# A two-block image network: second stage re-ordered, column pairs in the second convolution, tables by hand

### What is the reference?

```python
# x: 4 images of 64 x 64 positions, 96 channels
# block 1, on group-normed x
xi, z = split(x @ Win.T)                             # 192 channels each
xs = silu(dwconv3x3(xi))                             # 192 x 4096
dts, Bs, Cs = split(x_proj_w @ xs)                   # 12, 1, 1 rows
delta = softplus(dt_w @ dts + dt_b)
h[t] = exp(-delta[t]) * h[t-1] + delta[t]*Bs[t]*xs[t]  # scan over 4096 positions
hf = sum(alpha[i] * dwconv3x3(h, dilation=1, 3, 5))  # edge padding: 25 distinct taps
y = layernorm(hf * Cs + xs * Ds) * silu(z) @ Wout.T
# block 2, on the group-normed sum of x and y
z, xBCdt = split(u @ W_in)                           # 192, 326 channels
xBCdt = silu(dwconv3x3(xBCdt))
dt = softplus(dt + dt_bias)                          # 4 directions x 6 heads
out = ssd(x, dt, A, B, C)                            # rows, columns, and both reversed
g = out * silu(z)
return x + y + rmsnorm(g) @ W_out
```

### What does the change do?

Stage B becomes one stream of 24 chunks: softplus and scan run three chunks ahead, and their steps stand between the taps of an earlier chunk. TensorE takes 13 or 14 of the 25 taps (8 in the first chunk), and the state's projections become split F32R products with one row stack. VectorE's first tap adds TensorE's sum; most of softplus moves to ScalarE. Stage D's convolution works on column pairs: pair_inputs on GpSimd forms four combinations of each pair of columns with its neighbours, pair_weights four combinations of the three column taps; four products of 512 pairs stand for 1,024 positions, and VectorE puts the two columns together out of them. In stage E the softplus polynomial of degree eleven becomes t times five shifted squares (ScalarE makes the squares, VectorE one step for each); the transposes move in between the state steps, and ScalarE issues the staging transfers. ScalarE's tables are loaded by hand in every stage; in B, C, E and F it is one for logarithm and exponential together. In the diff, lines that are only indices, loads and semaphore names are left out.

```diff
-PE_TAPS = 10
+PE_TAPS = 14
...
+def softplus_squares():
+
+    import numpy as np
+    coeffs = np.array(softplus_poly())
+    roots = [z for z in np.roots(coeffs) if z.imag > 0]
+    assert 2 * len(roots) == len(coeffs) - 1
+    c = float(coeffs[0]) ** (1 / len(roots))
+    return [(c ** 0.5, -c ** 0.5 * float(z.real), c * float(z.imag) ** 2) for z in sorted(roots, key=lambda z: z.real)]
...
+        def pe_count(i):
+            return PE_TAPS - 6 if i == 0 else PE_TAPS - 1 + (i % 2 or i >= N - 2)
+
+        def dve_taps(i):
+            return taps[:len(taps) - pe_count(i)]
+
+        def pe_taps(i):
+            return [(n, taps[len(taps) - 1 - n]) for n in range(pe_count(i))]
...
+                def front(f):
+                    u, g, k, c = place(f)
+                    if f < CUTS:
+                        pe.wait_ge(cut, f + 1)
+                    if f >= 1:
+                        pe.wait_ge(bs_ready, f)
+                    rows(R[1], sel[:, 0, :], k, c, b_ps)
+                    if f >= 1:
+                        pe.wait_ge(x_ready, f)
+                    if f > AHEAD + 1:
+                        pe.wait_ge(cs_ready, f - AHEAD - 1)
+                    rows(R[0], dtw[:, g, :], k, c, dt_ps)
+
+                def conv(i, q):
+                    u, g, k, c = place(i)
+                    if q == 0:
+                        pe.wait_ge(padded, halo(i))
+                        pe.wait_ge(diags, g + 1)
+                        if i >= 2:
+                            pe.wait_ge(merged, i - 1)
+                    for m, col in pe_taps(i):
+                        last = pe.matmul(V[i % 2][:, q * BLK:(q + 1) * BLK], diag[:, g, m, :],
+                                         window(k, col, c * CROWS + q * ROWS, ROWS), start=(m == 0), stop=(m == pe_count(i) - 1))
+                    if q == CH // BLK - 1:
+                        last.then_inc(conv_ps, 1)
+
+                def back(i):
+                    u, g, k, c = place(i)
+                    if i >= 1:
+                        pe.wait_ge(cs_ready, i)
+                    pe.wait_ge(x_ready, min(i + AHEAD + 2, N))
+                    rows(R[0], sel[:, 1, :], k, c, c_ps)
+
+                for f in range(AHEAD):
+                    front(f)
+                conv(0, 0)
+                front(AHEAD)
+                conv(0, 1)
+                for i in range(N):
+                    if i + AHEAD + 1 < N:
+                        front(i + AHEAD + 1)
+                    if i + 1 < N:
+                        conv(i + 1, 0)
+                    back(i)
+                    if i + 1 < N:
+                        conv(i + 1, 1)
 
...
+                def logs(f):
+                    u, g, k, c = place(f)
+                    act.wait_ge(b_ps, f + 1)
+                    if f >= 2:
+                        act.wait_ge(scanned, f - 1)
+                    act.activation(bs[f % 2][:], R[1][:], ACT.Copy).then_inc(bs_ready, 1)
+                    act.wait_ge(dt_ps, f + 1)
+                    if f >= 1:
+                        act.wait_ge(de_ready, f)
+                    act.activation(x[:], R[0][:], ACT.Identity, bias=wv[:, g, 27:28]).then_inc(x_ready, 1)
+                    act.wait_ge(x_ready, f + 1)
+                    aown.up(act.activation(te[:], x[:], ACT.Relu, bias=top[:], scale=-1.0))
+                    aown.settle(act)
+                    aown.up(act.activation(te[:], te[:], ACT.Exp, bias=top[:], scale=-1.0))
+                    aown.settle(act)
+                    aown.up(act.activation(w1[:], te[:], ACT.Copy, bias=1.0))
+                    aown.settle(act)
+                    if f >= 1:
+                        act.wait_ge(du_ready, f)
+                        act.wait_ge(da_ready, f)
+                    act.activation(ln[:], w1[:], ACT.Ln).then_inc(ln_ready, 1)
+
+                def decay(f):
+                    u, g, k, c = place(f)
+                    act.wait_ge(de_ready, f + 1)
+                    if f >= 1:
+                        act.wait_ge(scanned, f)
+                    act.activation(da[:], ln[:], ACT.Exp, scale=wv[:, g, 29:30]).then_inc(da_ready, 1)
+
...
+                def soften(f):
+                    u, g, k, c = place(f)
+                    dve.wait_ge(ln_ready, f + 1)
+                    sown.up(dve.scalar_tensor_tensor(te[:], w1[:], -1.0, te[:], ADD, SUB))
+                    dve.wait_ge(bs_ready, f + 1)
+                    dve.wait_ge(xs_in[k][c], 32 * (g + 1))
+                    dve.tensor_tensor(bs[f % 2][:], bs[f % 2][:], xs[k][:, cols(c)], MUL).then_inc(xb_ready, 1)
+                    sown.settle(dve)
+                    sown.up(dve.tensor_tensor(ln[:], ln[:], te[:], SUB))
+                    sown.settle(dve)
+                    dve.wait_ge(x_ready, f + 1)
+                    dve.tensor_tensor(ln[:], x[:], ln[:], MAX).then_inc(de_ready, 1)
+                    dve.wait_ge(de_ready, f + 1)
+                    dve.wait_ge(xb_ready, f + 1)
+                    dve.tensor_tensor(bs[f % 2][:], bs[f % 2][:], ln[:], MUL).then_inc(du_ready, 1)
+
+                def scan(f):
+                    u, g, k, c = place(f)
+                    dve.wait_ge(du_ready, f + 1)
+                    dve.wait_ge(da_ready, f + 1)
+                    if f >= 2:
+                        dve.wait_ge(copied, f - 1)
+                    if f >= 1:
+                        dve.wait_ge(scanned, f)
+                    dve.tensor_tensor_scan(hb[f % 2][:], da[:], bs[f % 2][:], hb[(f - 1) % 2][:, CH - 1:CH] if c else 0.0,
+                                           MUL, ADD).then_inc(scanned, 1)
+
+                def tap(i, m):
+                    u, g, k, c = place(i)
+                    col = dve_taps(i)[m]
+                    v, w = window(k, col, c * CROWS, CROWS), wv[:, g, col:col + 1]
+                    if m == 0:
+                        dve.wait_ge(padded, halo(i))
+                        if i >= 2:
+                            dve.wait_ge(y_ready, i - 1)
+                        if i in LATE:
+                            chain.up(dve.tensor_scalar(acc[i % 2][:], v, w, None, MUL))
+                        else:
+                            dve.wait_ge(conv_ps, i + 1)
+                            dve.scalar_tensor_tensor(acc[i % 2][:], v, w, V[i % 2][:].rearrange("p (h w) -> p h w", w=W),
+                                                     MUL, ADD).then_inc(merged, 1)
+                    else:
+                        if m == 1 and i not in LATE:
+                            dve.wait_ge(merged, i + 1)
+                        else:
+                            chain.settle(dve)
+                        chain.up(dve.scalar_tensor_tensor(acc[i % 2][:], v, w, acc[i % 2][:], MUL, ADD))
+
+                def merge(i):
+                    chain.settle(dve)
+                    dve.wait_ge(conv_ps, i + 1)
+                    dve.tensor_tensor(flat(acc[i % 2]), flat(acc[i % 2]), V[i % 2][:], ADD).then_inc(merged, 1)
+
+                def times(i):
+                    if i in LATE:
+                        dve.wait_ge(merged, i + 1)
+                    else:
+                        chain.settle(dve)
+                    dve.wait_ge(cs_ready, i + 1)
+                    dve.tensor_tensor(flat(acc[i % 2]), flat(acc[i % 2]), cs[i % 2][:], MUL).then_inc(timed, 1)
+
+                def store(i):
+                    u, g, k, c = place(i)
+                    dve.wait_ge(timed, i + 1)
+                    if i >= 2:
+                        dve.wait_ge(y_out[i % 2], 32 * (i // 2))
+                    dve.scalar_tensor_tensor(yc[i % 2][:], xs[k][:, cols(c)], wv[:, g, 28:29], flat(acc[i % 2]), MUL, ADD).then_inc(y_ready, 1)
+
...
+                for i in range(N):
+                    n = len(dve_taps(i))
+                    last = i + AHEAD
+                    for m in range(n):
+                        tap(i, m)
+                        if i == 0:
+                            if m == 1:
+                                soften(last - 1)
+                            if m == 4:
+                                scan(last - 1)
+                                state_rows(last + 1)
+                            if m == 9:
+                                soften(last)
+                            if m == 13:
+                                scan(last)
+                        elif last < N:
+                            if m == 0:
+                                soften(last)
+                            if m == 4:
+                                scan(last)
+                    if last + 2 < CUTS:
+                        state_rows(last + 2)
+                    if i in LATE:
+                        merge(i)
+                    times(i)
+                    store(i)
...
             @block.scalar
             def _(act):
+                act.preload_act_table_set(LOG_EXPS)
                 act.wait_ge(eps_set, 1 + START)
 
...
+                def product(n, m, k):
+                    v, (c0, cn) = ORDER[k], TILES[m]
```

(224 more changed lines are left out.)

788 lines of the change are left out of this document (389 added, 399 removed).

### What does the profiler show before the change?

How to read it: one execution, slowest core, us unless ns; L and a number is a source line. 1 busy time by engine, 2 the same in 40 slices (tenths; PEclk the granted TensorE clock), 3 DMA queues, 4 the chain that set the end, 5 groups by cost and what they waited for, 6 DMA issues and landing times. The chain is left out here.

```text
span 3771.3 us, 53839 instructions
## 1 busy us (share of the span) xinstructions
PE 3066.9 (81%) x18480; PEld 1864.6 (49%) x18480; DVE 2296.7 (61%) x3460; ACT 1123.7 (30%) x1776; POOL 659.4 (17%) x868
## 2 busy tenths in 40 slices
PE   5999777877877878499999999469679669669788
PEld 3565422322322322276777767246346445346588
DVE  5555389988988856512212121489677688677543
ACT  3444232032032067311121111104203203203498
POOL 2222100000000000000000000168352158452100
PEclk9999877966966989799999999689789889889855
DMA  3332311011010066412111111654464664454586
GB/s 77 103 103 82 81 33 45 20 25 45 19 26 22 19 166 180 108 45 71 55 59 59 56 56 56 166 150 111 111 151 100 144 163 108 103 161 99 155 257 179
DMA packets 377601, 355.58 MB, mean 94 GB/s; under 512 B 118397, under 2 KB 307705, under 8 KB 375961
## 3 DMA queue, kind: packets, MB, share of 16 engines
q1 hardware_dynamic: 336432, 327.73, 32.4%
q10 hardware_dynamic: 40960, 25.20, 2.8%
HBM read 216.19 MB, written 136.58 MB: 94 GB/s over the span
## 5 line engine op out<-in xcount | busy, mean ns | idle before, releaser
L1130 PE MATMUL d_tile<-d_xcut,d_wide 96*128 (+3 forms) x2592 | 647.3, 407 | 25.9 <-DVE d_xcut L90 16.9
L1130 PEld LDWEIGHTS d_tile<-d_xcut,d_wide 96*128 96x128 f32 (+1 forms) x2592 | 445.9, 175 | 193.6 <-issue 28.1
L1610 ACT ACTIVATE e_Pm<-e_eps 128x384 f32<-128x384 f32 x512 | 223.3, 489 | 743.3 <-PE e_eps L1532 732.4
L1227 DVE COPY d_tok<-d_turn 128x326 f32<-128x326 f32 x128 | 63.7, 498 | 585.7 <-PE d_turn L1115 585.7
L799 DVE SCALAR_TENSOR_TENSOR b_acc<-b_hp,b_wv,b_acc 128x1024 f32<-128x1024 f32 x336 | 402.8, 1278 | 0.0
L686 PE MATMUL b_V<-b_hp,b_diag 128*128 128x512 f32 x480 | 232.0, 646 | 83.8 <-ACT b_hp L725 66.6
L264 PE MATMUL a_m<-a_cut,a_wide 96*96 96x512 f32 x1152 | 283.4, 399 | 15.3 <-DVE a_cut L448 15.3
L1463 POOL TENSOR_TENSOR e_xw<-e_t,e_wst 128x384 f32<-128x384 f32 x252 | 233.9, 947 | 333.7 <-DMA e_t<-scr_tm 157.4
L264 PEld LDWEIGHTS a_m<-a_cut,a_wide 96*96 96x96 f32 x1152 | 185.5, 163 | 104.7 <-issue 18.7
L1550 PE MATMUL e_inps<-e_H,e_ct 64*64 64x384 f32 x1024 | 221.6, 510 | 3.7 <-DVE e_H L1704 3.7
L1179 ACT ACTIVATE d_ev<-d_tile,d_bias 128x512 f32<-128x512 f32 (+1 forms) x96 | 65.9, 686 | 520.9 <-PE d_tile L1130 485.2
(11 more groups left out here) (223 smaller groups left out, 4836.6 us busy)
## 6 DMA issues: line engine op xcount, KB each, us to landing
e_t<-scr_tm SPq DMA_DIRECT2D x512, 128.0 KB, 3.0
scr_tm<-d_tok SPq DMA_DIRECT2D x32, 1036.0 KB, 4.7
e_t<-scr_tm SPq DMA_DIRECT2D x512, 48.0 KB, 2.3
scr_ys<-e_acc ACTq DMA_DIRECT2D x512, 48.0 KB, 2.2
f_y<-scr_ys SPq DMA_DIRECT2D x64, 384.0 KB, 4.1
scr_xs<-a_y SPq DMA_DIRECT2D x32, 384.0 KB, 3.0
scr_zs<-a_z SPq DMA_DIRECT2D x32, 384.0 KB, 3.5
b_xs<-scr_xs SPq DMA_DIRECT2D x12, 1024.0 KB
```

Of the source, the lines that this page charges most:

```text
L1130: last = pe.matmul(tile_ps[m][0:cn, :], wide[e][:, k, c0:c0 + cn], xcut[f][:, rows, dx:dx + W], start=(k == 0 and (e, f) == CUTS[0]), stop ...
L1610: last = act.activation(Pm[n % 2][:, d, :], e_ps[d][:, 0:NH * W], ACT.Exp)
```

### How long did it take before?

| | |
|---|---|
| profiled execution, span | 3773.09 us, 3771.3 us |
| busy, PE / DVE / ACT / POOL | 3066.9 / 2296.7 / 1123.7 / 659.4 us |
| B: DVE, ACT and PE busy, 943 to 1226 us (283 us) | 252.24, 58.77, 220.48 us, granted clock 0.77 |
| B: scan of one chunk, one closing product on DVE | 2.351 us, about 1.25 us |
| C: PE, DVE and ACT busy, 1400 to 1500 us | 84.13, 69.26, 72.98 us |
| D: PE and DVE busy, 1603 to 2168 us (565 us) | 546.98, 112.44 us, granted clock 0.98 |
| D: from one block to the next (starts at 2293.39 and 2316.57 us) | 23.18 us |
| E: PE, DVE and POOL busy, state steps, 2420 to 2460 us (40 us) | 24.19, 25.51, 17.76 us |
| E: the same, output chunks, 2580 to 2620 us (40 us) | 39.94, 37.82, 34.48 us |
| F: longest wait, 3500 to 3771 us | DVE for PE, 112.2 us in all |

### What was predicted before the run?

Stages run one after another, so savings add, with VectorE bounding B and TensorE D: B -160, D -190, E -60, C -20, F -40, sum -470 from about 3,800, giving 3,330 us, 8 in 10 between 3,220 and 3,450.

### Faster or slower?

Change in run time: -14.7%.

The changed kernel takes 3228.88 us (median of four runs) beside 3790.47 us for the kernel before in the same comparison: ratio 0.8528, 95% interval 0.8494 to 0.8562. The profiled execution lasted 3227.6 us from first to last instruction.

What follows compares the result with a forecast made beforehand.

Steps and rivals of the forecast that it cites:

- Stage B: Stage B, bound by VectorE: a chunk falls from 33 us to about 25.8, the stage to about 720 us: -160.
- Stage D: Stage D, bound by TensorE: column pairs cut 27 matmuls per tile and block to 18 per 512 positions: -190 us.
- starting point: Whole kernel before the change, with stages taken as they lie in the profile: about 3,800 us.
- way to slower: TensorE's granted clock stays near 0.60: B 1,065, D 925, together about 3,975 us; chance of slower 0.02.
- Stage E: Stage E: polynomial steps halve and eight transposes leave the state loop's front: about 15 us, four times: -60.
- Stages C and F: Stages C and F: each loses 64 table loads of 1.28 us; C gains 20 us, F 40.

### Why was the prediction right, and which terms were mis-sized?

The forecast was 3,330 us within 3,220 to 3,450; the kernel takes 3,229 us, near the lower end. The medians differ by 562 us and the two profiled executions by 544. Of these 544 us stage B (second stage, softplus, scan and dilated convolution) gave 203 and stage D (second convolution) 196. These two are the main cause: **VectorE's work in B went down and was laid beside TensorE's, and D has two thirds of its matmuls.** Together they are 73%.

The forecast was 101 us too high. Of this, 74 us are gains larger than forecast: 43 in B, 13 in C, 6 in D and 4 each in A, E and F. The rest is its starting point, 3,800 us, where the stages of the profiled execution add up to 3,771.

- **Stage D: right.** The step was that TensorE bounds D, so that 36 matmuls in place of 54 for each tile and 1,024 positions save 18 x 3 x 16 x 0.248 us = 214 us, less some 25 for longer setup and stalls. Measured: 196 us. With the terms made 54 again and all else as changed, D took 817.3 us, against 817.2 before the change. So a matmul saved was worth 0.227 us and not 0.248, which is 18 of the 25 us allowed. The longer setup is there too: 55 us from D's first transfer to its first product, where it was 36. Something else in D made up for it; what, the runs do not show.
- **Stage B: the mechanism was right, the size too small.** The step was that VectorE bounds B with 33 us a chunk of 1,024 positions (31.6 by its busy time before, 757.66 us for 24 chunks) and comes down to 25.8. In the changed kernel first taps follow one another 25.54 us apart, over 18 chunks, with TensorE and VectorE both 98% busy. The forecast took 26.5 us a chunk, with stalls, and 84 us for row splits and the start; measured are 24 x 25.54 = 613 us and 56 us. Those two allowances are the terms that were too large: 720 us were forecast, 669 measured, with a gain of 203 us where 160 were forecast.
- **What B's gain needs.** With the order of before but the new work, B took 866 us, against 872 before the change, since VectorE waited 4 us a chunk for ScalarE's longer softplus and 6 to 12 for TensorE's longer convolution. With the new order but four taps of each chunk back on VectorE, whose work was then 762 us as before the change (758), it took 792 us. Both together give 669. So the order is worth 80 us with ten taps on TensorE, the four taps another 123, and the moved work without the order 6. A third part, which the forecast counted in TensorE's sum and did not name as a condition, is that TensorE's projections of the state fell from 223.8 to 61.3 us (partly by the clock). By an estimate from these rows TensorE would otherwise have had up to 788 us of work in B (564.6 for the taps and 223.8), more than the 669 it takes. No run put the old projections back, so this is not shown.
- **TensorE's clock: no loss.** The forecast's way to slower was a granted clock that stays near 0.60 in B and D. In B's middle it was 1.00, the 2.4 GHz level, with TensorE busy 98% of the time, and 0.97 in D's middle, with TensorE busy 96%. With four taps back on VectorE it fell to 0.81 in B's middle, with TensorE busy 67%, and the time followed VectorE's count all the same.
- **Stage E: the sum was right, its parts were not.** The forecast was 15 us a pass from a softplus polynomial of half the steps and from transposes that leave the front; E gained 64 us in four passes. In the first pass the way from the start of softplus to the first state step fell from 42.2 to 18.8 us, but the 63 steps grew from 99.7 to 107.4 us, since the splits and transfers now run among them. The forecast left out this second part. With the transposes ahead of the steps again the kernel took 50 to 57 us more, and its first pass needed 42.2 us to the first step, as before, although its polynomial was the short one, and 98.0 us for the steps: what the shorter polynomial saved was lost again in the staging. There ScalarE issues the transfers between its evictions, and a group of transposes comes every 2.8 us, with one gap of 6.1, where SyncE issued them before and a group came every 2.1 us.
- **Stages C and F: right in kind, a little small.** The step was that 64 loads of ScalarE's function tables, 1.28 us each, leave each of the two stages, worth 20 and 40 us. Measured are 33 and 44. With two loads a round put back where they stood, F took 218.6 us (221.3 before the change, 177.7 after) and C 225.9 (234.1 and 201.1). So the loads are 41 of F's 44 us and 25 of C's 33; what gave the other 8 in C stays open. In F, 82 us of loads gave no more than this, and the profile puts the limit at the transfers now: DMA share 1.00, where it was 0.80, and VectorE's longest wait in F is for the loaded inputs, 63.7 us in all, where it had been for TensorE, 112.2 us. No run made the transfers lighter, so this limit is read and not tested. The Trainium skill, page "ScalarE: Activation LUTs", section "Table sets: the hidden batching unit", has one set that holds both the exponential and the logarithm; the trace agrees, with no load in the rounds of C and F after, where automatic loading had put in two a round. Its section "What ACT_TABLE_LOAD costs" gives about 1283 ns for the load itself; the trace has 1,283 ns as the mean. With the loads put back, the next activation in C begins 0.01 us behind a load's end.

### What carries over to other kernels?

Where two engines take turns, moving work off one of them may pay only together with an order that runs them side by side (here 6 us without the order, 203 with it). Then the split between them can be set by their price for one item (here 1.28 us a tap on VectorE, 1.76 us in two calls on TensorE, 564.6 us for 320 taps) until both are full. In a stage whose engine is 96% busy, a count of instructions times their price came near the gain (214 us counted, 196 measured in D), though the rest of the stage was rewritten too. A stage from which a serial cost is removed can meet its next limit soon: look in the profile before for what stands next, as the DMA share in F (0.80 before, 1.00 after).

### What did the runs show of the hardware?

In one execution the output loop of E's first pass, which was the same code as in the changed kernel, ran for three windows of 37 us at a granted clock of 0.50, the 1.2 GHz level, with TensorE busy in all of the 111 us; ahead of it TensorE had been busy 26 of 37 us at 0.82. The stage took 53 us more than in the changed kernel's profile. In an execution with the transposes ahead of the steps the output loop of the last pass ran at 0.50 for six such windows in a row, again with TensorE busy throughout; ahead of them it had been busy 33 of 37 us at 0.62. The runs do not show why the clock fell there.

A load of the table that is already there costs ScalarE the same as a switch to another one: 1,283 ns is the mean of the 32 loads at each place, with the loads of one and the same table put back into C and F as well as before the change. What such a load costs the stage depends on its place: in C two loads a round cost 57.8 us directly behind their functions, and 24.8 us where the second ran in the wait for another engine.
